# Expert slots of two block sizes, and a causal mask applied after the exponential, in a two-layer cross-attention kernel with a mixture of experts

### What does this kernel compute?

```python
# layer 0
x = layernorm(x + attn(x, x, x, causal=True))
x = layernorm(x + attn(x, ctx, ctx, causal=False))
w = softmax(x @ rw + rb); topw, topi = top_k(w, 2); topw = softmax(topw)
h = gelu(einsum('td,edf->etf', x, w1) + b1)       # 8 experts, d = 256, f = 1024
eo = einsum('etf,efd->etd', h, w2) + b2
x = layernorm(x + einsum('etd,te->td', eo, combine))
# layer 1
x = x + mha(x, x);   x = x + swiglu(x)
x = x + mha(x, ctx); x = x + swiglu(x)
```

### What does the change do?

The slots become 8 of two blocks (256 rows) and 7 of one block (128 rows), run alternately. Their sum is 23 blocks in place of 30. The arithmetic that gives each token its place and each slot its expert is new, and the places are ready before the experts' numbers. The high part of the second weight matrix is copied by GpSimd, no longer by ScalarE, and GpSimd scatters the ids only after the first two slots' tokens have landed. In the causal attention the units' mask matmuls go; GpSimd sets the probabilities of later keys to 0 by a select on the diagonal part, after ScalarE's exponential, and the product with V waits for it. The masks in the maxima stay. ORDER is another string with the same counts of letters.

```diff
-SLOT = 256
-SLOTS = (TOP * T + E * (SLOT - 1)) // SLOT
-ST = SLOT // P
+BLOCKS = (TOP * T + E * (P - 1)) // P
+LARGE = TOP * T // (2 * P)
+SMALL = BLOCKS - 2 * LARGE
+SLOTS = LARGE + SMALL
+SLOT_NO = (0,) + tuple(n for i in range(SMALL) for n in (i + 1, LARGE + i))
...
 ORDER = (
-    "RSSSRRSSSXSSSMMMMXMMMMMXMMXMYYUSUYMMMRUYYMMPMUMXUPMUPMMUMPMUXUPMMMUXXUMPMUPMMUNPMUXMUPMYUMMUYYPUMMUN"
+    "RSSSSRSXSSSMMMMRXSMMMXMXMMMSMYYUYURMMMUMPUMMMPMUYMMMUMUPMUMMPMUXXYPMMUYMNUMPRUMYMUPMPMUXUPMMUMUMXPMU"
...
-                        mm = pe.matmul(banks[e][:, i * w:(i + 1) * w], k, q, start=True, stop=not a.causal,
+                        mm = pe.matmul(banks[e][:, i * w:(i + 1) * w], k, q, start=True, stop=True,
                                        skip_group_check=i > 0)
-                    for m, ms in enumerate(masks(mask_k) if a.causal else ()):
-                        for e, (one, mask) in enumerate(ms):
-                            mm = pe.matmul(banks[e][:, i * w:i * w + P], one, mask, start=False, stop=(m == 1),
-                                           skip_group_check=i > 0)
...
-                pe.wait_ge(*b_free.when(("unit", SEGMENT[name], n0 + block - 1)))
+                if a.causal:
+                    pe.wait_ge(*pool_done.when(("masked", n0 + block - 1)))
+                else:
+                    pe.wait_ge(*b_free.when(("unit", SEGMENT[name], n0 + block - 1)))
...
-                            mm = pe.matmul(bank[:, 0:SLOT], w[m][:, c, f * P:(f + 1) * P],
-                                           slot_x(s % 2, n)[:, c, :], start=(i == 0), stop=(i == 3 * DC - 1))
+                            mm = pe.matmul(bank[:, 0:blocks_of(s) * P], w[m][:, c, f * P:(f + 1) * P],
+                                           slot_x(s, n)[:, c, :], start=(i == 0), stop=(i == 3 * DC - 1))
...
-                    for t in range(ST):
+                    for t in range(blocks_of(s)):
                         for i, (f, (m, n)) in enumerate(((f, p) for f in range(FC) for p in PASSES)):
...
+            def no_later_keys(step):
+                _, name, b, g, kt, j, n = step
+                a = ATTENTIONS[name]
+                hs, w = len(a.heads_of(kt, j)), S - a.queries_from(kt)
+                pool.wait_ge(*b_free.when(("unit", SEGMENT[name], n)))
+                p = prob_bufs[n % RING][:, 0:hs * w].rearrange("p (h q) -> p h q", h=hs)[:, :, 0:P]
+                pool.affine_select(out=p, in_=p, compare_op=ALU.is_ge, fill=0.0, base=0,
+                                   pattern=[[0, hs], [1, P]], channel_multiplier=-1).then_inc(*pool_done.next(("masked", n)))
...
+                def high_w2(s):
+                    if s >= 2:
+                        pool.wait_ge(*a_full.when(("eo", s - 2)))
+                    pool.wait_ge(*w2_load[s % 2].when(s))
+                    pool.tensor_copy(w2_part(s % 2, 0), w2_part(s % 2)).then_inc(*pool_done.next(("w2", s)))
+
+                high_w2(0)
+                for s in range(2):
+                    pool.wait_ge(*slot_in[s].when(s))
                 for t in range(NT):
+                    if t == TB:
+                        high_w2(1)
                     for k in range(TOP):
                         pool.indirect_dma_start(ids, ...)
                 for s in range(SLOTS):
...
+                    if s + 2 < SLOTS:
+                        high_w2(s + 2)
```

More of the change, by code:

```diff
@@ L30, with blocks_of, first_block, rows_of @@
 TOP = 2
-SLOT = 256
-SLOTS = (TOP * T + E * (SLOT - 1)) // SLOT
-ST = SLOT // P
+BLOCKS = (TOP * T + E * (P - 1)) // P
+LARGE = TOP * T // (2 * P)
+SMALL = BLOCKS - 2 * LARGE
+SLOTS = LARGE + SMALL
+ROWS = BLOCKS * P
+CASES = T // (2 * P)
+SLOT_NO = (0,) + tuple(n for i in range(SMALL) for n in (i + 1, LARGE + i))
+def blocks_of(s):
+    return 2 if SLOT_NO[s] < LARGE else 1
+def first_block(s):
+    return 2 * SLOT_NO[s] if SLOT_NO[s] < LARGE else LARGE + SLOT_NO[s]
+def rows_of(s):
+    return slice(first_block(s) * P, (first_block(s) + blocks_of(s)) * P)
 class Signal:
@@ L189 @@
 ORDER = (
-    "RSSSRRSSSXSSSMMMMXMMMMMXMMXMYYUSUYMMMRUYYMMPMUMXUPMUPMMUMPMUXUPMMMUXXUMPMUPMMUNPMUXMUPMYUMMUYYPUMMUN"
[L191 to L195, removed]
+    "RSSSSRSXSSSMMMMRXSMMMXMXMMMSMYYUYURMMMUMPUMMMPMUYMMMUMUPMUMMPMUXXYPMMUYMNUMPRUMYMUPMPMUXUPMMUMUMXPMU"
+    "NMUPMMUPYXUPMUMMUMPUNPMPUMNMUMLUPMLLMLUMLMRLXXPUMLMMMPLUXLMPMMUMULNUPUMXUMMPMUPUMMPUXMXMMUPMUXMXUMMP"
+    "UXMUMPNUPMMUPMUXUMNPUMPUMPXUNXUMMPUXUMPMUMUMPUMUMPMUMUPMUMUMPUMMUPMULUMPUMMUPUMLUMMPULMMUPUMUMPMULUM"
+    "PUMLULPUXMMULMPXMULUNPUMLUMPUMUMPMUUMMPUMUMPUMMUPUNUMMPUMUMPMUXUMPMUMUMPUXUMMPULUMPUXUMPUMMUPUMUMPMU"
+    "MUMPUNMUPUXMUNPMUMUMPUMUMPUMMUPUMUMPUMMUPUMMUPULUMPMUUMPMUMUMPUMUMPUMMUPUMUMPUMMUPUMMUPUNMUPMUMUMPUM"
+    "MUPUMMUPUMUMPUMMUPUNMUPUUPULUPUNUPULUPUUPUUPULUPULUPUULPLULPNLLLLLLLLL"
 )
@@ L239, in first_layer @@
     behind = {("split", "ca0", "q", 1, 1): [("load", "wsa1")],
-              ("sa0", B - 1, 3, TB - 1, 1, SA0_UNITS - 1): [("stack", "ca0", "k", u, c) for u in (2, 3) for c in range(DC)]}
-    fills = {("pv", "ca0", t // 8, t // 2 % 4, t % 2 * 4): ("fill", t) for t in range(SLOTS)}
+              ("sa0", B - 1, 3, TB - 1, 1, SA0_UNITS - 1): [("gain", "sa0", 0)] + [("stack", "ca0", "k", u, c) for u in (2, 3) for c in range(DC)]}
+    fills = {("pv", "ca0", t // 8, t // 2 % 4, t % 2 * 4): ("fill", t) for t in range(-(-ROWS // (2 * P)))}
     each, steps = {kind: iter(of) for kind, of in kinds.items()}, []
@@ L390, in program @@
         slot_no = sb("slot_no", [1, SLOTS])
+        case_no = sb("case_no", [P, 2, CASES])
         slot_ef = sb("slot_ef", [1, SLOTS])
         slot_e = sb("slot_e", [1, SLOTS], U32)
-        no_token = lg[0:SLOTS * SLOT // (NT * E), :, :].rearrange("p t e -> p (t e)").bitcast(U32)
+        no_token = lg[0:ROWS // (NT * E), :, :].rearrange("p t e -> p (t e)").bitcast(U32)
         def table(n, *shape, at=[0]):
@@ L410, in program @@
         rank = table((NT + 1) * E, NT + 1, E)
-        ends = table(4 * (4 + E), 4, 4 + E)
+        above = table(2 * E * CASES, 2, E, CASES)
+        ends = table(8 * (4 + E), 4, 2, 4 + E)
+        pair_row = table(4 + E, 4 + E)
+        base = table(1, 1)
+        single_row = table(E, E)
+        moved = table(E, E)
+        end_of = table(2 * E, 2 * E)[0:1]
+        wrapped = table(SMALL, SMALL)[0:1]
         place = table(NT * E, NT, E)
-        past = table(SLOTS * E, SLOTS, E)[0:1]
+        past = table(SLOTS * 2 * E, SLOTS, 2 * E)[0:1]
         token_id = table(TOP * NT, TOP, NT).bitcast(U32)
-        slot_id = table(SLOTS * ST, SLOTS, ST).bitcast(U32)
+        slot_id = table(BLOCKS, BLOCKS).bitcast(U32)
         b2 = table(D, D)[0:E]
@@ L435, in w2_part, with slot_hid, slot_x, slot_in_rows @@
             return room[:, at + 2048 * i:at + 2048 * (i + 1)]
[L437 to L444, removed]
+        def slot_hid(s, part):
+            at = 16384 + 4096 * (s % 2) + 2048 * part
+            return arena_r[:, at:at + 2048].rearrange("p (c t) -> p c t", c=FC)[:, :, 0:blocks_of(s) * P]
+        def slot_x(s, part):
+            return parts_r[:, s % 2, part, 0:DC * blocks_of(s) * P].rearrange("p (c t) -> p c t", c=DC)
         slot_gelu = probs[:, :, :].rearrange("p i t -> p (i t)").rearrange("p (c t) -> p c t", c=FC)
-        xS = [oT[:, i, :].rearrange("p (t d) -> p t d", t=ST) for i in range(2)]
-        yS = [x[:, :].rearrange("p (t d) -> p t d", t=ST) for x in (sums, rest)]
+        def slot_in_rows(s):
+            return oT[:, s % 2, 0:blocks_of(s) * D].rearrange("p (t d) -> p t d", d=D)
+        def slot_out_rows(s):
+            return (sums, rest)[s % 2][:, 0:blocks_of(s) * D].rearrange("p (t d) -> p t d", d=D)
         back = arena_f[:, 8192:8192 + TOP * NT * D].rearrange("p (k t d) -> p k t d", k=TOP, t=NT)
@@ L503, in v_head @@
             return vx[:, tile * 272 + h * 17:tile * 272 + h * 17 + 32]
-        sent = nc.dram_tensor("sent", (SLOTS * SLOT, D), F32, kind="Internal").ap()
-        returned = nc.dram_tensor("returned", (TOP * T + SLOTS * SLOT, D), F32, kind="Internal").ap()
-        ids = nc.dram_tensor("ids", (SLOTS * SLOT, 1), U32, kind="Internal").ap()
+        sent = nc.dram_tensor("sent", (ROWS, D), F32, kind="Internal").ap()
+        returned = nc.dram_tensor("returned", (TOP * T + ROWS, D), F32, kind="Internal").ap()
+        ids = nc.dram_tensor("ids", (ROWS, 1), U32, kind="Internal").ap()
         def bias_columns_of(att, which="kq"):
@@ L557, in program @@
         filled = signal("filled")
-        sent_out = signal("sent_out")
+        sent_out = [signal(f"sent_out{b}") for b in range(B)]
         b1_load = [signal(f"b1_load{i}") for i in range(2)]
@@ L1271, in experts_step @@
                 dve.wait_ge(*vec.now())
[L1273 to L1277, removed]
-                for i, by in enumerate((1, 2, 4)):
-                    link(dve.tensor_tensor(ends[:, i + 1, 4:4 + E], ends[:, i, 4:4 + E],
-                                           ends[:, i, 4 - by:4 - by + E], ALU.add))
@@ L1282, in experts_step @@
```

(76 more changed lines are left out.)

58 lines of the change are left out of this document (24 added, 34 removed).

### Where does the old version spend its time?

The page is one execution under the profiler, slowest core; times in us unless marked ns, Lnnn a source line. Parts: engine busy times, 40 slices in busy tenths (PEclk is TensorE's granted clock), DMA queues, the critical chain, the costliest instruction groups (busy, mean ns, idle before and its releaser), DMA issues. The chain is left out here.

```text
span 1068.8 us, 15315 instructions
## 1 busy us (share of the span) xinstructions
PE 958.6 (90%) x5718; PEld 620.8 (58%) x5718; DVE 662.3 (62%) x1021; ACT 538.6 (50%) x982; POOL 149.0 (14%) x126
## 2 busy tenths in 40 slices
PE   8999999999998747599999995899799989998997
PEld 4555544333333333499999982555478655544686
DVE  5667789888886254376777635555473387745733
ACT  3455446777778602388887824243252323333521
POOL 9100300020000106502111213000020300000200
PEclk9999999999999968699999997799899989989899
DMA  8434304010210017467676530030000370200001
GB/s 277 144 124 121 74 33 140 21 52 21 92 31 21 1 40 272 112 234 238 211 235 208 185 104 0 1 119 2 1 1 1 79 158 1 106 14 0 1 1 40
DMA packets 72020, 93.89 MB, mean 88 GB/s; under 512 B 20483, under 2 KB 49419, under 8 KB 71659
## 3 DMA queue, kind: packets, MB, share of 16 engines
q1 hardware_dynamic: 68587, 86.87, 26.5%
q0 software_dynamic: 2720, 6.04, 1.6%
q10 hardware_dynamic: 640, 0.00, 0.0%
HBM read 65.88 MB, written 17.33 MB: 78 GB/s over the span
## 5 line engine op out<-in xcount | busy, mean ns | idle before, releaser
L1104 DVE TENSOR_REDUCE negmax<-a_bank 128x2 f32<-128x1024 f32 (+2 forms) x240 | 260.9, 1114 | 44.0 <-PE a_bank L750 23.5
L1519 ACT ACTIVATE probs<-b_bank 128x512 f32<-128x512 f32 (+1 forms) x302 | 163.4, 589 | 128.0 <-PE b_bank L781 68.3
L792 PE MATMUL b_bank<-arena_r 64*128 64x512 f32 (+3 forms) x384 | 85.4, 443 | 17.9 <-ACT probs L1519 11.6
L820 PE MATMUL o_bank<-probs,vx 128*32 128x512 f32 (+3 forms) x548 | 100.4, 577 | 1.1 <-ACT probs L1519 1.1
L892 PE MATMUL b_bank<-parts_r,arena_r 128*128 128x256 f32 x720 | 89.1, 283 | 2.3 <-ACT probs L1577 2.3
L904 PE MATMUL a_bank<-arena_r 128*128 128x256 f32 x720 | 89.7, 285 | 0.0
L892 PEld LDWEIGHTS b_bank<-parts_r,arena_r 128*128 128x128 f32 x720 | 87.2, 191 | 2.7 <-ACT probs L1577 2.7
L904 PEld LDWEIGHTS a_bank<-arena_r 128*128 128x128 f32 x720 | 87.2, 192 | 0.0
L792 PEld LDWEIGHTS b_bank<-arena_r 64*128 64x128 f32 x384 | 37.6, 185 | 84.6 <-ACT probs L1519 49.8
L738 PE MATMUL a_bank<-arena_r 64*128 64x512 f32 (+3 forms) x384 | 81.8, 435 | 3.7 <-DVE negmax L1104 1.9
L1308 DVE TENSOR_TENSOR arena_r<-arena,arena_r 128x2048 fp32r<-128x2048 f32 x30 | 67.6, 2289 | 16.2 <-ACT arena_r L1568 16.2
(11 more groups left out here) (207 smaller groups left out, 1524.2 us busy)
## 6 DMA issues: line engine op xcount, KB each, us to landing
arena<-in_L_xattn_e_w SPq DMA_DIRECT2D x30, 1024.0 KB, 5.5
arena_r<-parts_r SPq DMA_DIRECT2D x42, 256.0 KB
arena_r<-scratch_kr SPq DMA_DIRECT2D x24, 256.0 KB, 10.2
scratch_kr<-parts_r SPq DMA_DIRECT2D x8, 512.0 KB
sent<-in_ctx SPq DMA_DIRECT2D x15, 256.0 KB, 3.3
oT<-sent SPq DMA_DIRECT2D x15, 256.0 KB, 5.2
arena_r<-scratch_k SPq DMA_DIRECT2D x12, 256.0 KB, 5.0
arena<-in_ctx SPq DMA_DIRECT2D x2, 1024.0 KB, 7.7
```

The lines of the kernel that those rows point to most:

```text
L792: mm = pe.matmul(banks[e][:, i * w:(i + 1) * w], k, q, start=True, stop=not a.causal, skip_group_check=i > 0)
L820: mm = pe.matmul(o_bank[at:at + w, q0:S], v_head(a, v_tile(a, b, kt), g * a.G + j), p, start=(kt == 0), stop=(kt == a.KT - 1), tile_positi ...
L1104: dve.tensor_reduce(negmax[:, gi % 2, half, qt, j:j + a.per_job], scores, AX.X, ALU.max, negate=True).then_inc(*a_free.next(step))
L1519: act.activation(prob_bufs[n % ring][:, 0:w], b_slot(key)[:, 0:w], ACT.Exp, scale=a.scale)\
```

### How fast was the old version?

| | before |
|---|---|
| median of 3 runs | 1068.32 us (1066.97 to 1071.98) |
| profiled execution's own time, span | 1070.55 us, 1068.8 us |
| granted TensorE clock, mean | 0.943 |
| TensorE matmul busy | 958.6 us (90%) |
| VectorE busy | 662.3 us (62%) |
| ScalarE busy | 538.6 us (50%) |
| GpSimd busy | 149.0 us (14%) |
| causal self-attention | about 30 to 187 us |
| routing and the scatter of the tokens | about 395 to 449 us |
| the experts' 15 slots | about 449 to 626 us |

### What did the forecast say?

The prediction took TensorE to bound the kernel in the causal attention and among the experts. From 1068.3 us it took 22 (experts), 6 (mask) and 3 (start of the experts), giving 1037 us, range 1024 to 1051.

### Faster or slower?

Run time went up by 3.5%.

The changed kernel takes 1106.88 us (1105.2 to 1108.58, 4 runs) against 1069.38 us (4 runs) of the kernel before: a ratio of 1.035, with a 95% interval of 1.0317 to 1.0384. It is slower by 37.5 us where 31 us less were forecast.

A forecast was written before the change was run, and what follows sets the result against it.

The forecast's parts named there:

- that the other engines, having less to do in a small slot, would not stand in the way: Experts: the other engines have less to do in a small slot too; VectorE has 36.46, ScalarE 40.54 of 50 us.
- each matmul taken away is worth its 118 ns: Experts: the pitch of a slot's matmuls is 50.00 us / 424 = 118 ns, used to price those removed.
- 3 us of gain to the scatter of the ids being held back: Start of the experts: holding the ids back should let the tokens reach TensorE some 3 us earlier.
- the count and pitch of the matmuls: Experts: seven slots each lose 24 second-layer matmuls at 118 ns; the 48 hidden matmuls keep their number.
- nothing from halving the columns of the hidden matmuls: Experts, hidden layer: no gain expected, since loading 128-column weights sets the pitch, 121 ns even with a single moving column.
- its strongest risk: Experts: 128-column hidden matmuls run slower than 256-column ones; at twice the pitch 40 us are added, ending near 1077 us.
- 22 us for the 168 second-layer matmuls and 14 transposes: Experts, seven one-block slots: 7 x 24 x 0.118 = 20 us saved, and 2 us more from two transposes each.
- 6 us for the causal mask: Causal attention: removing 256 matmuls of 18.1 us busy time gains 8 us, less 2 for products awaiting GpSimd's select.

### Why was the prediction wrong?

**The failed step: that the other engines, having less to do in a small slot, would not stand in the way, so that each matmul taken away is worth its 118 ns.** The prediction argued this from busy sums, VectorE 36.46 and ScalarE 40.54 of 50 us, and its sum has no term for a wait or for the clock. But what releases the next slot's hidden layer is a chain: transposes, high part of the tokens, high part of the weights on ScalarE (1.90 us), low part on VectorE (2.29 us). It took 5.4 us before, behind a second layer of 6.00 us, and was done 0.2 us before it was needed. The change halves the second layer to 3.13 us and leaves the chain as it is; with GpSimd's copy beside VectorE it even took 6.9 us.

**The main cause of the 37.5 us: the split of the next slot's first weights is no longer hidden, and the idle time takes TensorE's clock down.** Ahead of most one-block slots TensorE waits 3.75 us, and the granted clock is then 0.50 for some 15 us of unbroken matmuls, which costs about 6.4 us more. Such a pair of slots takes 30.7 us, where 23.7 us were needed before, and from the fifth slot on the slots take 164.8 us in place of 135.9. With the split moved ahead of the transposes, and nothing else changed, the kernel took 1075.3 us in place of 1106.9, and a pair 21.9 us at the full clock. With useless matmuls in the idle time (the second layer of the one-block slots done twice) it took 1086.2 us. GpSimd's copy of the second weights has a part in this, since it delays VectorE: with the copy back on ScalarE the wait was 2.55 us and the kernel took 1096.6 us.

**A second loss, among the first four slots.** The prediction gave 3 us of gain to the scatter of the ids being held back. The tokens reached TensorE 17.1 us after their last scatter was issued, against 14.3 before, so it brought nothing there. Behind it came a cost: the ids' scatter, interrupted by the wait for the second slot's weights, ended at 479 us and held the queue of the loads, and the fifth slot's hidden layer began 59.7 us after the first, not 45.45. But the held-back scatter is not shown to be the net cause. With it moved back behind the tokens' the stretch was 44.7 us, and the tokens came 16.6 us later, so that the fifth slot began at 501.5 us, against 499.9 in the changed kernel and 490.4 before. In every run with the small slots it began between 495 and 505 us, and with the mask and the order alone it was 484.6. What costs these 10 to 15 us is open.

**Right: the count and pitch of the matmuls.** The prediction expected nothing from halving the columns of the hidden matmuls. At the full clock 48 of them, with 128-column weights, took 5.58 us with 128 moving columns, 116 ns each, and 5.82 us with 256, 121 ns each: the gain is 0.24 us in a slot. The Trainium skill, "TensorE: Matmul & The Clock Gate", section "LDWEIGHTS (loading the stationary operand)", gives the load's time as the columns over 1.2, by which an estimate for 128 columns is 107 ns. The pitch of 116 ns is 9 ns above it; no row here shows a load alone, and at the low clock the pitch was 204 ns. That is nearly the doubling which the prediction named as its strongest risk, but it came through the clock and not through the form: the same form took 116 ns at the full clock, and the second layer's matmuls slowed beside it, from 5.99 to 7.84 us for 48.

**Right in kind, and far from the end: 22 us for the 168 second-layer matmuls and 14 transposes.** With the first weights split early and the ids scattered first, the slots from the fifth on took 124.5 us, against 135.9 before. That is 11.4 us of the 19 or so that their six small slots should give; the wait of 1.31 us in each two-block slot, behind the early split, takes most of the rest.

**Right: 6 us for the causal mask.** With the mask and the new order alone the kernel took 1063.3 us against 1069.9, ratio 0.9954 (0.9921 to 0.9986). It is luck in part that the number fits, since the new order is in it and the prediction gave it no term. The removed matmuls had 18.1 us of busy time, and with the order changed as well the gain was about a third of that. The selects (292 ns for 128 columns) cost little: the waits of TensorE that are put down to them come to 1.8 us in the changed kernel.

### What carries over to other kernels?

Before work is taken from the bounding engine, look at what else ends in the same stretch: measure the chain that prepares its next piece, from its trigger to its end, against the piece that hides it. Shares of busy time say nothing of this; here VectorE was at 73% and the slack was 0.2 us. And an idle time on TensorE is to be priced with the clock that follows it: here 3.75 us of waiting cost 10 us, and filling it with useless matmuls made the kernel 20.7 us faster.

### What did the runs show of the hardware?

Short waits between long runs of matmuls were enough to bring the clock down. After every wait of 2.5 to 4.0 us ahead of a one-block slot, in three kernels, the next 48 matmuls ran at the low clock for all or most of their time (8.45 to 10.0 us in place of 5.58). After shorter waits both came: the clock stayed at 1.00 after the waits of 1.31 us and after most of those of 0.9 us, and fell after one of 0.88 us and after one of 1.57 us that closely followed one of 1.45. It then stood at 0.50, 1.2 GHz, for some 15 us in the changed kernel although TensorE was busy all the time.

A load of 1 MB took long when it was issued in or shortly behind a scatter of the 4-byte ids: 12.0, 13.7 and 12.7 us for the three that were issued from 449 to 455 us in the changed kernel, where the median of such loads is 6.1 us. The DMA engines' share was 0.80 for 13 GB/s from 448 to 452 us, but 0.01 from 444 to 448, where ids were scattered as well; so what occupies the engines is not shown.
